# One more of 26 embedding features read by one-hot matmul in place of a gather, in a recommendation tower

## The chip, the cores and the metric

The kernel runs on one core of a Trainium2 chip. The metric is the time of one execution in device microseconds (us), smaller is better. Engines are named as in the profile: PE (TensorE), DVE (VectorE), ACT (ScalarE), POOL (GpSimd) and SP (SyncE, which only issues transfers).

## The reference

512 samples each have a dense vector of 128 numbers and 26 ids, one for each embedding table. Each id picks a row of 128 numbers from its table. The 27 vectors of a sample are multiplied with one another, the 351 products of different pairs and the dense vector feed a tower of three layers:

```
e = stack([tbl_f[ids[:, f]] for f in range(26)])            # 512 x 26 x 128
all_emb = concatenate([bottom[:, None, :], e], axis=1)      # 512 x 27 x 128
z = einsum('bfd,bgd->bfg', all_emb, all_emb)[upper triangle]  # 512 x 351
h = relu(concatenate([z, bottom], 1) @ W_top1 + b_top1)     # 512 x 512
h = relu(h @ W_top2 + b_top2)                               # 512 x 256
y = h @ W_top3                                              # 512 x 1
```

Table 0 has 125,000 rows. Tables 6, 8, 12 to 15, 21 and 23 have 12,500, tables 4, 9, 10, 11, 17, 24 and 25 have 1,250, and the ten others have 1,000. All numbers are float32.

## The kernel before, in words

The samples are split into four tiles of 128 (t = 0 to 3). The kernel needs every vector transposed, with the 128 numbers of a vector on the partitions, in a tile `embT`. There are two ways into it.

**Gathered features.** `GATHER` holds 16 features. For each tile and feature POOL issues one indirect transfer (L369) that reads 128 rows of a table into `emb`, which holds two tiles (t % 2). POOL issues all 64 of them in one run, tile after tile, and waits only before tiles 2 and 3 for the transposes that free its buffer. PE transposes each feature with one instruction (L521), in batches given by `_cuts` (L51): slots 0 to 3, 4 to 7, 8 to 10, 11 to 14, and 15 alone, so five batches of 4, 4, 3, 4 and 1 features for a tile. A batch is written ("turn", t, n). PE waits at a batch (L517) until all its gathers have landed, and (L519) until the copy of the batch two before it has freed one of the two PSUM banks. ACT or DVE then copies the batch to `embT` (L242). `TAKERS` (L88) names who: ACT for all batches ahead of the last one-hot table, afterwards ACT for even n and DVE for odd n.

**One-hot features.** `ONEHOT` holds ten features, those with tables of 1,000 rows. Such a table lies as 125 partitions x 8 rows (`OP`, `ORS`), and all 512 samples are looked up at once. SP loads the ids as a broadcast (L326, 256 KB) and the table (L320 or L332 by way of `load_rows`, 512 KB) into one of three buffers. From table 3 on it waits first (L325) for DVE to have finished with the table three before. ACT makes a second copy of the ids less one (L381) and the upper part of the table in two halves (L396). DVE compares ids with row numbers, two rows of the table in one instruction (L464, four a table), and subtracts the upper part from the table (L469). PE then accumulates over the 8 rows with the upper part (L503) and over the 8 rows with the lower part (L508), 16 matmuls of 512 columns. `upper_sb`, `lower_sb` and `hot` have two buffers each. DVE starts table i when PE has finished table i - 2 (L456), ACT likewise (L388). The result of two tables, a pair, lies in one of three PSUM pairs (`pair_ps`), and ACT copies it to `embT` (`pair_out`, L399 to L414). The last pair is copied in two pieces, tile 0 first, and each piece counts up `hot_out`. Five pairs, so six counts.

**The order of the work** is written out by hand in `steps()` (L65). PE, ACT and DVE all follow the list `STEPS`. First come the ten tables with eight batches between them: batches 0 to 4 of tile 0 and 0 to 2 of tile 1, one after each table from the second to the ninth. After table 9 (the tenth, counted from 0) come turn (1, 3) and turn (1, 4). Then come the grams: `gram(t, h)` is 64 matmuls (L538) that multiply the features of a sample with one another, in two halves a tile. ACT and DVE copy the result to `z_sb` (L255), DVE merges it (L262 to L266), and the three layers follow (L543, L560, L602, L610), mixed with the batches of tiles 2 and 3. The first gram waits for `hot_out` to reach `NPAIRS` and for the batches of tile 0 (L223 to L232). The second one waits for `NPAIRS + 1` (L529).

SP's queue is: the ids of the gathers, tables 0 to 4, the dense vectors `bot_sb`, tables 5 to 9, and right behind them the weights: `w1p_sb` (768 KB), `w1b_sb` (256 KB), `w2_sb` (512 KB) and `small_sb`. The rows of a feature in `embT` are slots, and the weights of layer 1 are laid out on the host to match (`pair_place`).

Of the kernel before, what the change touches and what calls it, by code (L numbers as in the profile page):

```python
# [21 lines left out]
H1, H2 = 512, 256  # L22
C1, C2 = H1 // P, H2 // P

ONEHOT = [1, 2, 3, 5, 7, 16, 18, 19, 20, 22]
GATHER = [f for f in range(26) if f not in ONEHOT]
NO = len(ONEHOT)
NG = len(GATHER)
# [6 lines left out]
for _n, _s in enumerate(HOT_SLOTS):  # L35
    SLOTS[_s] = ONEHOT[_n] + 1
ROWS = [*range(NF), CUT, CUT + 1, NF - 1, NF - 1, CUT + 1]
# [2 lines left out]
PAIR_ROWS = {0: [(CUT, 2, (0, 1)), (NF, 2, (0, 1)), (NF + 4, 1, (1,))], 1: [(NF - 2, 2, (0, 1)), (NF + 2, 2, (1, 1))]}  # L40

OP = 125
ORS = [8] * 10
OR = max(ORS)
HALF_OF = [r // 2 for r in ORS]
BEFORE = [sum(ORS[:i]) for i in range(NO + 1)]
NPAIRS = (NO + 1) // 2
# [17 lines left out]
def steps():  # L65

    hot = [("hot", i) for i in range(NO)]
    turn = [[("turn", t, n) for n in range(NBT)] for t in range(T)]
    gram = [[("gram", t, h) for h in range(NH)] for t in range(T)]
    l1 = [[("l1", t, g) for g in range(2)] for t in range(T)]  # L70
    l2, l3 = ([(layer, t) for t in range(T)] for layer in ("l2", "l3"))
    early = turn[0] + turn[1][:3]
    out = hot[:2]
    for n, x in enumerate(hot[2:]):
        out += early[n:n + 1] + [x]
    out += early[NO - 2:] + turn[1][3:]
    out += [gram[0][0], turn[2][0], gram[0][1], gram[1][0], turn[2][1], *l1[0], gram[1][1], turn[2][2], l2[0]]
    out += [turn[2][3], l1[1][0], turn[2][4], l3[0], gram[2][0], l1[1][1], turn[3][0], gram[2][1], l2[1]]
    out += [turn[3][1], l1[2][0], l3[1], turn[3][2], l1[2][1], turn[3][3], turn[3][4]]
    return out + [*gram[3], ("bottom", T - 1), l2[2], ("last", T - 1), l3[2], l2[3], l3[3]]  # L80


STEPS = steps()

L1_ENDS = [("l1", t, 1) for t in range(T - 1)] + [("last", T - 1)]
# [30 lines left out]
def tower(nc, bottom, ids, ids_t, tbls, hot_tbls, w1p, w1b, w2, small, out):  # L116
# [5 lines left out]
    with ctx:  # L122
# [195 lines left out]
        def _(sp):  # L318
            def load_rows(a, r0, r1, table, landed):
                sp.dma_start(tbl_sb[:, a, r0:r1, :], table[:, r0:r1, :]).then_inc(landed, 16)  # L320

            def load_table(i):
# [5 lines left out]
                if i == 0:  # L328
                    load_rows(a, 0, HALF_OF[0], table, first_in)
                    load_rows(a, HALF_OF[0], ORS[0], table, tbl_in[a])  # L330
                else:
                    load_rows(a, 0, ORS[i], table, tbl_in[a])  # L332

# [18 lines left out]
        def _(pool):  # L352
            pool.memset(ident[:], 0.0).then_inc(ident_zero, 1)

            pool.iota(row_i[:, 0], pattern=[[1, OR]], base=0, channel_multiplier=ORS[0]).then_inc(const_set, 1)
            pool.iota(row_i[:, 1], pattern=[[1, OR]], base=0, channel_multiplier=OR).then_inc(const_set, 1)
# [315 lines left out]
```

## Time and profile before

| | us |
|---|---|
| three runs | 107.23 (median), 105.41, 109.1 |
| the profiled execution, its own time | 106.44 |
| its span, first to last instruction | 104.6 |
| PE, POOL, DVE, ACT busy in the span | 94.4, 65.4, 70.5, 59.1 |

The span is what the views of the trace cover, and their times count from its start. The 1.84 us between the span and the execution's own time lie outside it. The one granted clock of the core, as a mean over the span, is 0.982 of full speed.

### The profile page before, as it was taken

The numbers are of one execution on the slowest core, as the hardware profiler recorded it, in microseconds if no ns is written. First come the engines' busy times: TensorE is split into PE (matmuls) and PEld (weight loads), VectorE is DVE, ScalarE is ACT, GpSimd is POOL, SyncE is SP. The second block draws the span as 40 slices with busy tenths as digits, with TensorE's granted clock in tenths as the row PEclk, the third lists the DMA queues.
The fourth block names the chain that finished last, engine by engine and source line by source line (L and its number), as shares of the span: only waits on it lengthen the run. The fifth ranks groups of instructions, "written<-read, shape, count | busy, mean of one in ns | idle before, by whom it ended". The sixth has DMA issues, their size and how long they took to land.

```text
span 104.6 us, 2463 instructions
## 1 busy us (share of the span) xinstructions
PE 94.4 (90%) x964; PEld 78.6 (75%) x964; DVE 70.5 (67%) x158; ACT 59.1 (56%) x139; POOL 65.4 (63%) x73
## 2 busy tenths in 40 slices
PE   5999999799999993799999969979999697998982
PEld 2358887588888881688889969978999676997970
DVE  6999999699999999840028896491366804198210
ACT  4066649987886994421088972372386342196221
POOL 5777777787777777777777777777777770000000
PEclk9999999999999999669999999999999999999999
DMA  1789798968886999922222212122212210000000
GB/s 45 219 307 393 189 305 234 332 265 262 192 297 258 211 294 392 277 76 50 50 55 52 56 50 56 50 58 66 56 52 55 52 50 25 0 6 0 3 6 1
DMA packets 6334, 14.12 MB, mean 135 GB/s; under 512 B 1713, under 2 KB 2225, under 8 KB 6322
## 3 DMA queue, kind: packets, MB, share of 16 engines
q1 hardware_dynamic: 4274, 9.76, 29.5%
q0 software_dynamic: 2048, 4.20, 14.4%
q8 instruction: 8, 0.13, 0.5%
q14 instruction: 4, 0.03, 0.1%
HBM read 13.95 MB, written 0.00 MB: 133 GB/s over the span
## 4 chain that ended last, share of the span: by engine, by line
PE 41%; POOL 24%; DVE 14%; DMA 9%; issue 9%; ACT 1%; DVEq 0%
POOL emb L369 24%; PE gram_ps L538 12%; DVE z_sb L255 10%; PE mlp_ps L560 8%; DMA emb<-in_tbl_dram,ids_sb 7%; PE gram_ps L503 5%; PE turn_ps L521 4%; PE gram_ps L508 3%; PE mlp_ps L543 2%; PE mlp_ps L610 2%; PE mlp_ps L602 2%; DMA ids_sb<-in_ids_dram 2%; DVE z_sb L262 2%; PE turn_ps L583 1%; PE mlp_ps L583 1%
## 5 line engine op out<-in xcount | busy, mean ns | idle before, releaser
L369 POOL DMA_INDIRECT emb<-in_tbl_dram,ids_sb x64 | 64.0, 999 | 20.1 <-issue 19.2
L464 DVE TENSOR_SCALAR hot<-ids_bc,row_f 125x1024 fp32r<-125x1024 int32 x38 | 26.8, 763 | 0.0
L255 DVE COPY z_sb<-gram_ps 32x128 f32<-32x128 f32 (+1 forms) x64 | 17.0, 266 | 11.9 <-PE gram_ps L538 9.4
L255 ACT COPY z_sb<-gram_ps 32x128 f32<-32x128 f32 (+1 forms) x64 | 15.7, 245 | 9.7 <-PE gram_ps L538 8.3
L503 PE MATMUL gram_ps<-hot,upper_sb 125*128 125x512 f32 x64 | 18.2, 431 | 0.0
L538 PE MATMUL gram_ps<-embT 128*64 128x56 f32 x512 | 16.2, 223 | 1.0 <-ACT embT L242 0.8
L538 PEld LDWEIGHTS gram_ps<-embT 128*64 128x64 f32 x512 | 15.5, 138 | 2.1 <-ACT embT L242 1.2
L508 PE MATMUL gram_ps<-hot,lower_sb 125*128 125x512 f32 x64 | 16.0, 391 | 0.0
L503 PEld LDWEIGHTS gram_ps<-hot,upper_sb 125*128 125x128 f32 x64 | 12.7, 206 | 2.7
L242 ACT COPY embT<-turn_ps 128x512 f32<-128x512 f32 (+2 forms) x15 | 8.7, 582 | 10.2 <-PE turn_ps L521 10.1
L508 PEld LDWEIGHTS gram_ps<-hot,lower_sb 125*128 125x128 f32 x64 | 12.0, 189 | 2.8 <-DVE lower_sb L469 0.3
L469 DVE TENSOR_TENSOR lower_sb<-tbl_sb,upper_sb 125x1024 fp32r<-125x1024 f32 (+1 forms) x12 | 12.3, 1037 | 1.9 <-ACT upper_sb L396 1.9
L521 PE MATMUL turn_ps<-ident,emb 128*128 128x128 f32 x64 | 10.4, 281 | 3.0 <-DMA emb<-in_tbl_dram,ids_sb 3.0
L396 ACT CAST upper_sb<-tbl_sb 125x512 fp32r<-125x512 f32 x20 | 11.5, 624 | 2.5 <-DMA tbl_sb<-in_hot_tables_dram 2.4
L560 PE MATMUL mlp_ps<-z_sb,w1p_sb 128*128 128x128 f32 x72 | 10.2, 278 | 2.2 <-DVE z_sb L266 2.2
L411 ACT COPY embT<-gram_ps 128x1024 f32<-128x1024 f32 (+3 forms) x8 | 9.1, 1215 | 5.1 <-PE gram_ps L508 5.1
L521 PEld LDWEIGHTS turn_ps<-ident,emb 128*128 128x128 f32 x64 | 7.5, 140 | 5.1 <-DMA emb<-in_tbl_dram,ids_sb 3.8
L560 PEld LDWEIGHTS mlp_ps<-z_sb,w1p_sb 128*128 128x128 f32 x72 | 9.0, 192 | 2.7 <-DVE z_sb L262 2.7
L381 ACT ACTIVATE ids_bc<-ids_bc 125x512 int32<-125x512 int32 x10 | 6.3, 635 | 4.5 <-DMA ids_bc<-in_ids_t_dram 4.5
L602 PE MATMUL mlp_ps<-h_sb,w_sb 128*128 128x128 f32 x64 | 8.0, 278 | 0.0
L242 DVE COPY embT<-turn_ps 128x512 f32<-128x512 f32 x5 | 3.5, 705 | 6.5 <-PE turn_ps L521 6.4
L602 PEld LDWEIGHTS mlp_ps<-h_sb,w_sb 128*128 128x128 f32 x64 | 7.5, 192 | 0.3 <-ACT h_sb L293 0.2
(50 smaller groups left out, 70.3 us busy)
## 6 DMA issues: line engine op xcount, KB each, us to landing
tbl_sb<-in_hot_tables_dram SPq DMA_DIRECT2D x9, 512.0 KB, 6.0
ids_bc<-in_ids_t_dram SPq DMA_DIRECT2D x10, 256.0 KB, 4.7
emb<-in_tbl_dram,ids_sb POOLq DMA_INDIRECT x64, 4.4
w1p_sb<-in_w_pairs_dram SPq DMA_DIRECT2D x1, 768.0 KB, 7.5
tbl_sb<-in_hot_tables_dram SPq DMA_DIRECT2D x2, 256.0 KB, 4.9
w_sb<-in_W_top_dram SPq DMA_DIRECT2D x1, 512.0 KB, 10.2
bot_sb<-in_bottom_t_dram SPq DMA_DIRECT2D x1, 256.0 KB, 7.6
w1b_sb<-in_w_bottom_dram SPq DMA_DIRECT2D x1, 256.0 KB, 9.1
```

The source lines that it names most:

```text
L242: copy(dst, src).then_inc(turn_out[TAKERS[u]], 1)
L255: last = copy(dst.rearrange("p w b (k q) -> p w b k q", k=2), own)
L369: pool.indirect_dma_start(emb[:, t % 2, s, :], None, tbls[f], bass.IndirectOffsetOnAxis(ids_sb[:, t, f:f + 1], 0))\
L396: nc.scalar.copy(upper_sb[0:OP, b, r:r + n], tbl_sb[0:OP, a, r:r + n])\
L464: nc.vector.tensor_scalar(hot[0:OP, b, r:r + 2, :], ids_bc[0:OP, a, :, :], rows[0:OP, r:r + 1], None, ALU.is_equal).then_inc(hot_ready, 2)
L469: nc.vector.tensor_tensor(lower_sb[0:OP, b, r:r + step], tbl_sb[0:OP, a, r:r + step], upper_sb[0:OP, b, r:r + step].bitcast(fp32), ALU.sub ...
L503: nc.tensor.matmul(bank, upper_sb[0:OP, b, r, :], hot[0:OP, b, r, :], start=(r == 0), stop=False)
L508: last = nc.tensor.matmul(bank, lower_sb[0:OP, b, r, :], hot[0:OP, b, r, :], start=False, stop=(r == ORS[i] - 1))
L521: last = nc.tensor.transpose(turn_ps[u % NBANK][:, (s - s0) * P:(s - s0 + 1) * P], emb[:, t % 2, s, :], ident[:])
L538: last = nc.tensor.matmul(out, own.rearrange("p j s -> p (j s)"), windows, start=True, stop=True)
L560: last = nc.tensor.matmul(h1_place(t)[c], w1p_sb[:, b, c * P:(c + 1) * P], z_sb[:, t % 2, 0, b, :, :].rearrange("p j q -> p (j q)"), start ...
L602: last = nc.tensor.matmul(place[m], w2_sb[:, c, m * P:(m + 1) * P], h1_sb[:, c, :], start=(c == 0), stop=(c == C1 - 1))
```

## The change

Feature 24 moves from `GATHER` to `ONEHOT`, where it is table 10, the last. Its table has 1,250 rows and so lies as 125 partitions x 10 rows. With that the constants shift: 11 one-hot tables in 6 pairs, the last pair with one table; 15 gathered features, in batches of 4, 4, 3, 3 and 1; `OR`, the row count of the buffers, is 10. Turn (1, 3) moves ahead of the last one-hot table in the list of steps.

```diff
-ONEHOT = [1, 2, 3, 5, 7, 16, 18, 19, 20, 22]
+ONEHOT = [1, 2, 3, 5, 7, 16, 18, 19, 20, 22, 24]
 GATHER = [f for f in range(26) if f not in ONEHOT]
...
-ORS = [8] * 10
+ORS = [8] * 10 + [10]
 OR = max(ORS)
...
-    early = turn[0] + turn[1][:3]
+    early = turn[0] + turn[1][:4]
     out = hot[:2]
     for n, x in enumerate(hot[2:]):
         out += early[n:n + 1] + [x]
-    out += early[NO - 2:] + turn[1][3:]
+    out += early[NO - 2:] + turn[1][4:]
```

## Rows read from the trace of the kernel before

**Rows 1.** The page: busy time of the engines, and the chain that ended last.

```profile
PE 94.4 (90%) x964; PEld 78.6 (75%) x964; DVE 70.5 (67%) x158; ACT 59.1 (56%) x139; POOL 65.4 (63%) x73
...
PE 41%; POOL 24%; DVE 14%; DMA 9%; issue 9%; ACT 1%; DVEq 0%
```

**Rows 2.** The page's costliest groups: transposes of gathered features; at the end, idle time.

```profile
L521 PE MATMUL turn_ps<-ident,emb 128*128 128x128 f32 x64 | 10.4, 281 | 3.0 <-DMA emb<-in_tbl_dram,ids_sb 3.0
```

**Rows 3.** Timeline of PE: start, duration of the merged instructions, [idle before].

```profile
19.92 0.66 PE L521 MATMUL turn_ps<-ident,emb 128*128 128x128 f32 x4 [0.64 <-DMA emb<-in_tbl_dram,ids_sb]
...
24.08 0.49 PE L521 MATMUL turn_ps<-ident,emb 128*128 128x128 f32 x3
24.32 2.08 PE L503 MATMUL mlp_ps<-hot,upper_sb 125*128 125x512 f32 x8
26.25 1.98 PE L508 MATMUL mlp_ps<-hot,lower_sb 125*128 125x512 f32 x8
28.06 0.60 PE L521 MATMUL turn_ps<-ident,emb 128*128 128x128 f32 x4
28.42 2.08 PE L503 MATMUL mlp_ps<-hot,upper_sb 125*128 125x512 f32 x8
...
38.19 1.98 PE L508 MATMUL gram_ps<-hot,lower_sb 125*128 125x512 f32 x8
42.51 0.80 PE L521 MATMUL turn_ps<-ident,emb 128*128 128x128 f32 x4 [2.34 <-DMA emb<-in_tbl_dram,ids_sb]
42.96 3.62 PE L503 MATMUL gram_ps<-hot,upper_sb 125*128 125x512 f32 x8
46.42 1.98 PE L508 MATMUL gram_ps<-hot,lower_sb 125*128 125x512 f32 x8
...
52.22 0.71 PE L521 MATMUL turn_ps<-ident,emb 128*128 128x128 f32 x5
53.11 2.08 PE L538 MATMUL gram_ps<-embT 128*64 128x56 f32 x64 [0.18 <-issue]
```

**Rows 4.** Windows: PE, PEld, DVE, ACT, POOL busy; granted clock, DMA share, GB/s.

```profile
40.00:42.50 2.50, 0.17 (x1) 0.00 (x0) 2.50 (x4) 1.06 (x1) 1.92 (x2) 1.00 1.02 370
42.50:46.40 3.90, 3.89 (x12) 3.20 (x13) 2.79 (x4) 1.73 (x3) 2.99 (x3) 0.56 0.57 168
...
53.10:88.90 35.80, 32.81 (x552) 30.26 (x552) 20.64 (x68) 20.05 (x68) 25.05 (x27) 1.00 0.21 53
```

**Rows 5.** Three single gathers, by start: duration (ns), then start to landing (us).

```profile
L369 POOL DMA_INDIRECT emb<-in_tbl_dram,ids_sb x1: 947/947/947, 29.6 to 29.6; - x1
DMA to landing us min/median/max: 5.9/5.9/5.9
...
L369 POOL DMA_INDIRECT emb<-in_tbl_dram,ids_sb x1: 942/942/942, 33.5 to 33.5; - x1
DMA to landing us min/median/max: 6.7/6.7/6.7
...
L369 POOL DMA_INDIRECT emb<-in_tbl_dram,ids_sb x1: 1021/1021/1021, 34.7 to 34.7; - x1
DMA to landing us min/median/max: 7.7/7.7/7.7
```

**Rows 6.** Timeline of SP's transfer issues around 34 us.

```profile
33.52 0.33 SPq L326 DMA_DIRECT2D ids_bc<-in_ids_t_dram  x1
...
34.36 0.43 SPq L342 DMA_DIRECT2D w1p_sb<-in_w_pairs_dram  x1
```

**Rows 7.** Timeline of DVE: tables 8 and 9.

```profile
37.31 2.85 DVE L464 TENSOR_SCALAR hot<-ids_bc,row_f 125x1024 fp32r<-125x1024 int32 x4
40.09 1.21 DVE L469 TENSOR_TENSOR lower_sb<-tbl_sb,upper_sb 125x1024 fp32r<-125x1024 f32 x1
41.22 2.85 DVE L464 TENSOR_SCALAR hot<-ids_bc,row_f 125x1024 fp32r<-125x1024 int32 x4
```

**Rows 8.** Groups by form, ACT: copies to `embT` of 128x256 and 128x128.

```profile
L411 ACT COPY embT<-gram_ps 128x256 f32<-128x256 f32 x1 | 0.6, 593 | 3.2 <-PE gram_ps L508 3.2
...
L242 ACT COPY embT<-turn_ps 128x128 f32<-128x128 f32 x4 | 1.7, 413 | 3.9 <-PE turn_ps L521 3.9
```

## The prediction

> **What bounds the kernel now.** I read the page first. PE is busy for 94.4 of 104.6 us, and the chain that ended last gives PE 41% and POOL 24% of the span [rows 1]. So PE is close to being the bound all the way, and somewhere it hangs on the gathers that POOL issues. The group of the transposes says for how long: PE stood idle for 3.0 us ahead of them, all of it for gathered rows [rows 2]. The timeline of PE says where. The 3.0 us are two stalls, 0.64 us at turn (0, 1) and 2.34 us at turn (1, 1), which starts at 42.51 [rows 3]. Behind the one-hot tables no batch waits for its gathers.
>
> The second stall costs more than it shows. Matmuls of a table follow one another by 1.93 us for the eight with the upper part (24.32 to 26.25) and 1.81 us for the eight with the lower part (26.25 to 28.06) [rows 3]. The lower part of table 7 starts at 38.19, so PE is free at 40.00, and turn (1, 1) could have started there: 2.51 us lost. The four transposes then take 0.45 us (42.51 to 42.96) where turn (0, 3) took 0.36 (28.06 to 28.42), and the next eight matmuls 3.46 us (42.96 to 46.42) in place of 1.93 [rows 3]. The granted clock in this stretch is 0.56 of full speed, so most of it ran at 1.2 GHz instead of 2.4 [rows 4]. Stall and low clock together are 2.51 + 0.09 + 1.53 = 4.13 us. The stall of 0.64 us was followed by no such loss.
>
> Why the gather was late: the last of turn (1, 1) is the gather of 34.73, the 24th that POOL starts, and it took 7.7 us to land, against 5.9 for the one of 29.58 [rows 5]. Just ahead of it SP had issued table 9 (from 33.52), and right behind that the weights, from 34.36 [rows 6]: 768 KB for the table with its ids and 1,536 KB of weights, while the transfers moved 370 GB/s at a DMA share of 1.02 [rows 4].
>
> **What the change adds on PE.** Table 10 has 10 rows, so 20 matmuls. Sixteen take 3.74 us (24.32 to 28.06), four more at 1.81 / 8 = 0.226 us each make 4.65 us [rows 3]. It stands on PE's path in full.
>
> **What it removes and moves on PE.** One transpose a tile goes. A batch of three takes 0.24 us (24.08 to 24.32), one of four 0.36, so 0.12 us a tile [rows 3]; before the first gram that is turn (0, 3) and turn (1, 3). At present turns (1, 3) and (1, 4) stand behind the last table and cover ACT's copy of the last pair: from the end of the table at 52.22 to the first gram at 53.11 are 0.89 us [rows 3]. Afterwards only one transpose stands there. ACT's first piece has one feature in place of two, 128x128 in place of 128x256. I take 0.41 us, the 413 ns of the batch copy of that size, in place of 593 ns [rows 8]; so 0.89 - 0.18 = 0.71 us. Turn (1, 3) comes on top with 0.24 us, outside that cover. Sum before the first gram, without any stall: +4.65 + 0.24 + 0.71 - 0.89 - 0.12 = +4.59 us.
>
> **The stall at turn (1, 1).** POOL has one gather less ahead of tile 1, so the last gather of turn (1, 1) is now the 23rd, the one that starts at 33.48. Also, SP's next issue after table 9 is now table 10, and that waits at L325 until DVE has finished table 7. DVE starts the compares of table 8 at 37.31 [rows 7], so table 10 and the weights queued behind it start about 3.9 us later than the weights did, at 37.4. In the kernel before the gather of 33.48 took 6.7 us, to 40.15, with the weights beside it. Without them the nearest row is that of 29.58, which started as a table load was issued: 5.9 us [rows 5], to 39.4. PE reaches turn (1, 1) at 40.00 - 0.12 = 39.88. I expect no stall, hence no low clock: -4.13 us. The bounds are 39.4 (0.5 us to spare) and 40.15 (0.3 us of stall).
>
> **The burst meets the next batch.** Now turn (1, 2) is the one at risk. Its last gather is the 26th, started at 37.38 with the train of POOL as it is, just as SP sends table 10 with its ids (640 + 256 KB) and the 1,536 KB of weights. In the kernel before the gather in that position was the one of 33.48: 6.7 us. The table is 128 KB larger, 0.35 us at 370 GB/s. So it lands at 37.38 + 6.7 + 0.35 = 44.4. PE comes to it at 39.88 + 0.36 + 3.74 = 43.98. Stall: 0.4 us, too short, by the one of 0.64 us, to lose the clock. Bounds: landing after 5.9 us, no stall; after 7.7 + 0.35 us, at 45.4, 1.4 us of stall.
>
> At this place the Trainium skill, DMA: Bandwidth & Descriptors, section Queues, rings and completion order, says that each transfer engine takes turns between the queue rows that have work, a packet at a time. By that rule a gather would share with SP's queue instead of standing behind all of it, and the depth of SP's backlog would matter little: the gather would land as beside a table load alone, there would be no stall at turn (1, 2), and the sum below would be 0.4 us less. The 6.7 and 7.7 us against 5.9 [rows 5] speak for some effect of the backlog, and I keep the 0.4.
>
> **The other engines.** POOL issues 60 gathers in place of 64. Its train ends earlier, which nothing waits for in the stretch of the grams. DVE gets five compares and one subtraction more. A table costs it 3.91 us now (37.31 to 41.22), 1.13 of which (40.09 to 41.22) are the subtraction [rows 7]. For ten rows: 5 x 0.70 + 1.25 x 1.13 = 4.9 us. DVE begins table 9 at 41.22 and table 10 at 45.1, and is through at 50.1. PE finishes table 9 at 44.4 + 0.24 + 3.74 = 48.4, turn (1, 3) at 48.6, and the upper part of table 10 at 50.9, where it first needs the subtraction. So DVE is 0.8 us ahead: its work costs nothing as long as turn (1, 1) doesn't hold ACT up; without a stall at turn (1, 2) it is 0.4. If DVE lost its lead, the excess would be paid one for one, up to about 0.5 us. ACT gets a copy of ids, two larger halves and one copy of a single feature more, some 3 us, but it is idle between its steps. Its copy of ids waits for the new broadcast (issued at 37.4, so in about 43), and behind it on ACT only the copy of turn (1, 2) is queued, which is not due before 44.6. The weights land about 4 us later, before 51, and their first user is layer 1 behind 60 us.
>
> **The grams.** From 53.1 to 88.9 PE is busy for 32.8 of 35.8 us [rows 4] and its gaps are waits for the copies and merges of ACT and DVE, which the change leaves. Turn (3, 3) with three features is copied 0.2 us sooner by DVE, ahead of gram (3, 0), which waits for it: -0.2 us. The transposes that go elsewhere lie beside such waits or give 0.1.
>
> **Sum.** +4.59 - 4.13 + 0.4 - 0.2 = +0.7 us. The profiled execution took 106.44 us, so 107.1. The median of the runs is 107.23, 0.8 above the profiled one; as the stall and the clock that go are just what may differ between runs (they spread from 105.4 to 109.1), I don't add that.
>
> **Rivals.**
> 1. *The stall moves to turn (1, 2), with the low clock.* The burst delays the 26th gather as it delayed the 24th: landing at 45.4, 1.4 us of stall, and the clock falls again for 0.09 + 1.53 us. For: the same pattern stands in the trace. Against: 0.64 us of idle had no such effect, and 1.4 may be too short as well. Time: 106.44 + 4.59 - 4.13 - 0.2 + 1.4 + 1.6 = 109.7, slower. It decides from about 1 us of stall on.
> 2. *Turn (1, 1) still waits.* The gather of 33.48 is as slow as its neighbour, 7.7 us, whatever SP does, and lands at 41.2: 1.3 us of stall in place of 2.5, at full clock. 107.1 + 1.3 = 108.4. For: 6.7 us in the trace. Against: the weights no longer compete.
> 3. *The gathers pace the kernel.* POOL is 24% of the chain [rows 1], and four gathers fewer at 0.94 + 0.30 us are 5.0 us. If PE's work after 53 were paced by POOL too, the end would come at 101.4 us. Against: no batch there waits for a landing [rows 2, 3]. A milder form, in which runs of the kernel before commonly lose more than the profiled one (up to 109.1) and the changed one doesn't, gives some 2% of gain over the median.
> 4. *The change doesn't take the gathers off the path at all*, and the full 4.59 is paid: 111. Only with a stall as long as before.
>
> **How the numbers follow.** Forecast 60%, rival 1 20%, rival 2 8%, rival 3 with its milder form 9%, rival 4 3%. Slower by over 2%, which is about what a measurement of this kernel can tell from no change, are rivals 1 and 4 and a part of the forecast's own spread (its bound of 1.4 us of stall): 0.25. Faster by over 2% is rival 3 and a little of the spread of runs: 0.12. The rest, 0.63, is within 2%. The forecast's own range, by the bounds of the landings and the spread of runs, is 106.0 to 108.2. The wide one reaches into rivals 1 and 3: 105.0 to 109.8.
>
> **What would show it.** PE's timeline: turn (1, 1) near 39.9 with no idle time before it, turn (1, 2) near 44.4 with 0 to 0.5, no stretch of low clock before the first gram, that one near 53.8 in place of 53.11, and from there the same distance to the end, 0.2 less. SP's weights issued from about 38.3 instead of 34.36. Twenty matmuls for table 10 in 4.65 us. The prediction is wrong if a stall of over 1 us stands at any batch, if DVE's subtraction of table 10 ends PE's wait, or if the span behind the first gram changes by over 0.5 us.

## The result, and the profile after

| | median us | lowest | highest | runs |
|---|---|---|---|---|
| before | 107.09 | 105.18 | 109.1 | 10 |
| changed | 107.12 | 106.92 | 108.74 | 10 |

The ratio of the changed kernel to the one before is 1.0157, with a 95% interval of 1.0093 to 1.0222: it is slower, by 0.9 to 2.2%, and whether by more than 2% stays open. The ratio is taken without the runs that lie over 1.5% above the fastest of their own kernel, and of the ten runs of before only four are within that (105.18 to 106.5), so it compares the changed kernel with before at its best. The medians over all runs are equal. The sum of the prediction, 107.1, met the median of the changed kernel. That it did so to 0.02 us is luck, as the runs of that kernel spread over 1.8 us and the profiled one took 107.91. What the sum was set against, an execution of before at 106.44, was not what the kernel before can do.

The page of the changed kernel, whose profiled execution took 107.91 us, busy time and chain, to be read against [rows 1]:

```profile
PE 97.5 (92%) x980; PEld 80.1 (75%) x980; DVE 74.4 (70%) x163; ACT 60.6 (57%) x144; POOL 63.3 (60%) x69
...
PE 62%; DVE 14%; POOL 8%; DMA 8%; issue 5%; ACT 1%; DVEq 0%
```

PE's share of the chain went from 41 to 62%, POOL's from 24 to 8%. The timeline of PE, against [rows 3]:

```profile
20.89 0.66 PE L521 MATMUL turn_ps<-ident,emb 128*128 128x128 f32 x4 [0.85 <-DMA emb<-in_tbl_dram,ids_sb]
...
39.05 1.98 PE L508 MATMUL gram_ps<-hot,lower_sb 125*128 125x512 f32 x8
40.87 0.60 PE L521 MATMUL turn_ps<-ident,emb 128*128 128x128 f32 x4
41.23 2.09 PE L503 MATMUL gram_ps<-hot,upper_sb 125*128 125x512 f32 x8
43.16 1.98 PE L508 MATMUL gram_ps<-hot,lower_sb 125*128 125x512 f32 x8
45.06 0.55 PE L521 MATMUL turn_ps<-ident,emb 128*128 128x128 f32 x3
...
49.35 2.54 PE L503 MATMUL mlp_ps<-hot,upper_sb 125*128 125x512 f32 x10
51.73 2.44 PE L508 MATMUL mlp_ps<-hot,lower_sb 125*128 125x512 f32 x10
54.00 0.27 PE L521 MATMUL turn_ps<-ident,emb 128*128 128x128 f32 x1
54.67 2.08 PE L538 MATMUL gram_ps<-embT 128*64 128x56 f32 x64 [0.40 <-issue]
```

Turn (1, 1) starts at 40.87, 1.82 us behind the start of the lower part of table 7, so without a wait. Turn (1, 2) comes at 45.06, 0.09 us later than it could. Table 10 takes 49.35 to 54.00, the 4.65 us of the prediction. From its end to the first gram are 0.67 us (0.71 was expected). From there to the end of the span are 51.4 us, 51.5 before. Two windows, against [rows 4], show the full clock where it was 0.56, and the burst of transfers now between 42.5 and 46.4:

```profile
40.00:42.50 2.50, 2.50 (x15) 2.07 (x14) 2.50 (x4) 1.43 (x2) 1.89 (x3) 1.00 0.93 160
42.50:46.40 3.90, 3.90 (x20) 3.03 (x19) 3.90 (x6) 2.56 (x6) 2.98 (x4) 1.00 1.01 396
```

The first gram is at 54.67, where 53.8 was expected. Turn (0, 1) already starts 0.97 us later (20.89 against 19.92), long before anything that the change adds to PE, and that covers the difference. The first gathers scatter: the gather of 8.75 took 2.26 us on POOL, that of 8.67 before 1.56 us. The weights were issued from 38.92, 0.6 us later than expected.

DVE's part of table 10 is through well before PE needs it at 51.73:

```profile
49.15 1.48 DVE L469 TENSOR_TENSOR lower_sb<-tbl_sb,upper_sb 125x1280 fp32r<-125x1280 f32 x1
```

So the profile bears out the working of the changed kernel. The question left is the kernel before: why taking away its stall, read as 4.13 us, does not gain 4.13 us.

### The profile page after: what moved, and what is told of

The parts are those of the page before. It is cut to its first block, busy times and chain, and to the rows that moved or that the text cites. A ratio compares the mean times of both kernels' runs of the same rounds, so it can differ in the third digit from the quotient of the medians.

```text
span 106.1 us, 2509 instructions
## 1 busy us (share of the span) xinstructions
PE 97.5 (92%) x980; PEld 80.1 (75%) x980; DVE 74.4 (70%) x163; ACT 60.6 (57%) x144; POOL 63.3 (60%) x69
## 4 chain that ended last, share of the span: by engine, by line
PE 62%; DVE 14%; POOL 8%; DMA 8%; issue 5%; ACT 1%; DVEq 0%
PE gram_ps L538 12%; DVE z_sb L255 10%; PE gram_ps L503 9%; PE gram_ps L508 9%; POOL emb L369 8%; PE mlp_ps L560 8%; DMA emb<-in_tbl_dram,ids_sb 6%; PE mlp_ps L503 6%; PE mlp_ps L508 6%; PE turn_ps L521 5%; PE mlp_ps L543 2%; PE mlp_ps L610 2%; PE mlp_ps L602 2%; DVE z_sb L262 2%; DMA ids_sb<-in_ids_dram 2%
## 5 line engine op out<-in xcount | busy, mean ns | idle before, releaser
L369 POOL DMA_INDIRECT emb<-in_tbl_dram,ids_sb x60 | 61.9, 1031 | 18.8 <-issue 17.1
L464 DVE TENSOR_SCALAR hot<-ids_bc,row_f 125x1024 fp32r<-125x1024 int32 x43 | 30.3, 763 | 0.0
L503 PE MATMUL gram_ps<-hot,upper_sb 125*128 125x512 f32 x64 | 17.0, 405 | 0.2 <-DVE hot L464 0.2
L469 DVE TENSOR_TENSOR lower_sb<-tbl_sb,upper_sb 125x1024 fp32r<-125x1024 f32 (+2 forms) x13 | 13.7, 1067 | 0.6 <-ACT upper_sb L396 0.6
L396 ACT CAST upper_sb<-tbl_sb 125x512 fp32r<-125x512 f32 (+1 forms) x22 | 13.0, 641 | 2.0 <-DMA tbl_sb<-in_hot_tables_dram 1.9
L503 PEld LDWEIGHTS gram_ps<-hot,upper_sb 125*128 125x128 f32 x64 | 11.3, 188 | 3.4 <-issue 0.5
L242 ACT COPY embT<-turn_ps 128x512 f32<-128x512 f32 (+2 forms) x16 | 9.3, 582 | 5.8 <-PE turn_ps L521 5.7
L411 ACT COPY embT<-gram_ps 128x1024 f32<-128x1024 f32 (+1 forms) x7 | 8.3, 1256 | 4.9 <-PE gram_ps L508 4.9
L381 ACT ACTIVATE ids_bc<-ids_bc 125x512 int32<-125x512 int32 x11 | 7.0, 641 | 6.0 <-DMA ids_bc<-in_ids_t_dram 6.0
L294 DVE TENSOR_SCALAR h_sb<-mlp_ps,small_sb 128x128 f32<-128x128 f32 x7 | 2.2, 347 | 7.3 <-PE mlp_ps L560 5.1
```

Of the source, the lines that this page charges most:

```text
L242: copy(dst, src).then_inc(turn_out[TAKERS[u]], 1)
L369: pool.indirect_dma_start(emb[:, t % 2, s, :], None, tbls[f], bass.IndirectOffsetOnAxis(ids_sb[:, t, f:f + 1], 0))\
L396: nc.scalar.copy(upper_sb[0:OP, b, r:r + n], tbl_sb[0:OP, a, r:r + n])\
L464: nc.vector.tensor_scalar(hot[0:OP, b, r:r + 2, :], ids_bc[0:OP, a, :, :], rows[0:OP, r:r + 1], None, ALU.is_equal).then_inc(hot_ready, 2)
L469: nc.vector.tensor_tensor(lower_sb[0:OP, b, r:r + step], tbl_sb[0:OP, a, r:r + step], upper_sb[0:OP, b, r:r + step].bitcast(fp32), ALU.sub ...
L503: nc.tensor.matmul(bank, upper_sb[0:OP, b, r, :], hot[0:OP, b, r, :], start=(r == 0), stop=False)
```

## The experiments

Theory A, from the prediction: the stall at turn (1, 1), with its low clock, is what stands between the kernel before and PE's path. The rivals are that the gathers set the end as well (theory B in the later runs), that the weights have nothing to do with the landing, and that the spread of before comes from elsewhere.

| run | median us | lowest to highest | median of before beside it | ratio to before, interval |
|---|---|---|---|---|
| before again | 107.43 | 105.12 to 108.81 | 107.3 | 1.0016, 0.9948 to 1.0083 |
| weights late | 107.26 | 106.15 to 108.61 | 107.3 | 1.0127, 1.0035 to 1.0218 |
| 60 gathers, PE as before | 103.08 | 102.77 to 103.73 | 107.3 | 0.977, 0.9708 to 0.9831 |
| changed, weights first | 108.86 | 108.28 to 109.47 | 107.3 | 1.032, 1.0247 to 1.0393 |
| 2 gathers less, tiles 2, 3 | 106.12 | 103.37 to 108.47 | 107.26 | 0.9847, 0.9687 to 1.0007 |
| 2 gathers less, tiles 0, 1 | 104.06 | 102.67 to 104.9 | 107.26 | 0.9807, 0.9635 to 0.9979 |
| changed, table of 8 rows | 106.27 | 105.77 to 106.96 | 107.26 | 1.0072, 1.0024 to 1.0121 |
| half hot | 105.78 | 105.0 to 106.5 | 107.26 | 1.0016, 0.9957 to 1.0076 |
| batches one later | 106.04 | 105.36 to 107.36 | 106.57 | 1.0089, 1.0029 to 1.015 |
| changed, order back | 107.09 | 106.76 to 107.97 | 106.57 | 1.0206, 1.0111 to 1.0301 |
| half hot, order back | 105.11 | 104.6 to 106.25 | 106.57 | 0.9967, 0.9922 to 1.0012 |

A third look at before, a single run of 107.08 us, is told below.

### Before, again

No edit.

> The kernel before, unchanged, for more runs with their span and granted clock. Theory A (the profiled execution of before, at 106.44 us, was one with the low clock, and the runs at 105.2 to 105.5 are those in which the stall at turn (1, 1) did not bring it): runs near 105.2 have a mean granted clock of about 1.0, runs at 106.4 and above one of about 0.98 or lower, and the distance is 1.3 to 1.7 us, the loss read in the trace. Rival (the spread comes from the early transfers, before turn (0, 1), and the clock is low in all of them): clock 0.98 in every run, whatever its time.

Of the 82 runs of before that were timed in this experiment and beside all of them, 27 show a mean granted clock of about 0.984 and have a median of 107.87 us. The 55 others, at about 1.00, have a median of 106.27 but reach from 104.46 to 108.66. So the runs with the low clock are 1.6 us longer, the waits that bring it included, but it doesn't explain the spread. Theory A falls for that part.

A part of the spread lies outside the span. From the span to the execution's own time it is 1.76 to 3.17 us in these 82 runs, over 2 us in 39 of them, with the low clock or without. In all 66 runs of the changed kernel, its variants, the half-hot versions and the kernel with 60 gathers it is 1.75 to 1.93. No run shows what this time is. By the spans, the median of before is 105.15 us and that of the changed kernel 105.5.

The trace of this run, of 108.81 us, has seven waits for gathers, 5.0 us in all, and the last of them stand where the prediction said that no batch waits. PE's timeline there:

```profile
87.70 0.66 PE L521 MATMUL turn_ps<-ident,emb 128*128 128x128 f32 x4 [0.60 <-DMA emb<-in_tbl_dram,ids_sb]
89.06 0.33 PE L521 MATMUL turn_ps<-ident,emb 128*128 128x128 f32 x1 [0.71 <-DMA emb<-in_tbl_dram,ids_sb]
```

And the window behind them, with the columns of [rows 4]:

```profile
90.00:93.40 3.40, 3.40 (x78) 3.40 (x78) 0.40 (x2) 0.40 (x2) 0.00 (x0) 0.59 0.02 5
```

The low clock of this run came behind the waits for the last gathers, in the last grams, and not at turn (1, 1). There it waited only 0.72 us:

```profile
42.44 0.66 PE L521 MATMUL turn_ps<-ident,emb 128*128 128x128 f32 x4 [0.72 <-DMA emb<-in_tbl_dram,ids_sb]
```

The start of the batch hardly differs from the 42.51 of the first profile. PE's arrival does: it began turn (1, 0) at 37.47 here and at 35.92 there, as here it had waited longer at batches of tile 0 (1.11 and 0.55 us against 0.64). At full clock, the first gram came at 51.46, 1.65 us ahead of the first profile's 53.11.

### The weights issued later

```diff
+            sp.wait_ge(lower_ready, 16)
             sp.dma_start(w1p_sb[:], w1p).then_inc(w1_in, 16)
```

> Before, with one wait more on SP: the weights are issued only when DVE has finished table 7, as in the changed kernel, some 3.9 us later. Theory A (the weights behind table 9 make the 24th gather late): it lands after about 5.9 us, at 40.6, the stall at turn (1, 1) falls from 2.5 to about 0.6 us and the low clock goes: 103.0 us if the base is 106.4, and 2 us under the fast runs of before, ratio 0.98. Rival (packets of the two queues take turns, so the weights cost the gather nothing, and the landing is late for another reason): stall and time as before, ratio 1.00.

PE's timeline:

```profile
39.36 1.98 PE L509 MATMUL gram_ps<-hot,lower_sb 125*128 125x512 f32 x8
41.17 0.60 PE L522 MATMUL turn_ps<-ident,emb 128*128 128x128 f32 x4
...
53.71 0.66 PE L522 MATMUL turn_ps<-ident,emb 128*128 128x128 f32 x4 [1.24 <-DMA emb<-in_tbl_dram,ids_sb]
...
58.95 0.66 PE L522 MATMUL turn_ps<-ident,emb 128*128 128x128 f32 x4 [0.70 <-DMA emb<-in_tbl_dram,ids_sb]
...
87.06 0.66 PE L522 MATMUL turn_ps<-ident,emb 128*128 128x128 f32 x4 [0.82 <-DMA emb<-in_tbl_dram,ids_sb]
...
88.26 0.33 PE L522 MATMUL turn_ps<-ident,emb 128*128 128x128 f32 x1 [0.55 <-DMA emb<-in_tbl_dram,ids_sb]
```

The stall at turn (1, 1) is gone (39.36 + 1.81 = 41.17), as theory A expected. The time is not: the median stayed (107.26 against 107.3). What was won at 41 was given back at turns (2, 0), (2, 1), (3, 3) and (3, 4), 3.3 us of waits for gathers, and behind the last two the clock fell to 0.59 of full speed from 90 to 94 us. Five of the six runs show that low clock (0.983 or 0.984 as a mean), the sixth took 106.15 us. The stall had hidden a second bound.

### Fewer gathers, all of PE's work

```diff
                     for s in range(s0, s1):
+                        if s == 14:
+                            continue
                         f = GATHER[s]
...
-                pe.wait_ge(gathered[t][n], 16 * (s1 - s0))
+                pe.wait_ge(gathered[t][n], 16 * (s1 - s0 - (s0 <= 14 < s1)))
...
-                                               emb[:, t % 2, s, :], ident[:])
+                                               emb[:, t % 2, 13 if s == 14 else s, :], ident[:])
```

> Before, with the gather of feature 24 left out in every tile; its transpose takes the rows of the feature ahead of it, so PE, ACT and DVE do all their work and only POOL has 60 gathers in place of 64. SP is as before. Theory A: the last gather of turn (1, 1) starts 1.3 us sooner and lands about 1 to 2.3 us sooner, stall 0.2 to 1.5 us, no low clock: 103 to 104 us. Rival (the burst of weights decides the landing, whenever the gather starts in it): lands at about 42 as before, ratio 1.00. Rival (POOL's train paces the grams too): 4 us and more are gained, the stretch behind the first gram gets shorter than 51.5 us.

This kernel leaves out the look-up of feature 24. 103.08 us: four gathers fewer, with nothing added, take 4.2 us off the median, but only 2.3%, some 2.4 us, off the best runs of before. The trace keeps a wait of 0.74 us at turn (1, 1) and has none behind the first gram, so PE's path is the bound here. The changed kernel, with the same 60 gathers, is 4.0 us above this one (107.12 against 103.08). That is table 10 on PE's path, for which the prediction had 4.59 us less 0.2 in the grams; this run's own wait at turn (1, 1), 0.7 us, makes up about the rest.

### The changed kernel with the weights first

```diff
-            for i in range(5, NO):
+            for i in range(5, NO - 1):
                 load_table(i)
             sp.dma_start(w1p_sb[:], w1p).then_inc(w1_in, 16)
...
             sp.dma_start(small_sb[:], small).then_inc(small_in, 16)
+            load_table(NO - 1)
```

> The changed kernel with SP's weights issued ahead of table 10, so where they were before, right behind table 9. Theory A (the change frees turn (1, 1) mainly by starting its last gather sooner, the weights add 0.8 us to it): that gather lands 6.7 us after its start, a stall of 0.3 us at turn (1, 1), ratio to the changed kernel 1.00 to 1.005. Rival (the later weights are what frees it): a stall of over 1 us at turn (1, 1), with or without low clock, 1 to 3 us longer than the changed kernel.

108.86 us, more than theory A allowed. The stall at turn (1, 1) is 0.5 us. Another part is new: the ids of table 10, issued at 38.12, stand behind the weights on SP's queue. Timelines of ACT, DVE and PE:

```profile
46.91 0.63 ACT L382 ACTIVATE ids_bc<-ids_bc 125x512 int32<-125x512 int32 x1 [3.33 <-DMA ids_bc<-in_ids_t_dram]
...
47.68 3.56 DVE L465 TENSOR_SCALAR hot<-ids_bc,row_f 125x1024 fp32r<-125x1024 int32 x5 [1.79 <-ACT ids_bc L382]
...
52.69 2.55 PE L509 MATMUL mlp_ps<-hot,lower_sb 125*128 125x512 f32 x10 [0.28 <-DVE lower_sb L470]
```

ACT waits for them, DVE waits for ACT, and PE waits for DVE: the lead of DVE that the prediction put at 0.4 to 0.8 us is gone once table 10 comes late. The order on SP's queue in the change is the better one.

### Two gathers less, late or early

The same edit as with 60 gathers, with the condition `t >= 2` in one kernel and `t < 2` in the other; each leaves out the look-up of feature 24 in two tiles.

> Before, with the gather of feature 24 left out in tiles 2 and 3 only (its transpose takes the neighbour's rows), so nothing changes up to the first gram, and POOL's train ends two gathers, 2.6 us, sooner. Theory B (the kernel before has two bounds that end within 1 us of each other: PE's path, and POOL's train, whose last landing is followed by 16 to 17 us of work that can't be moved up): the waits for gathers behind the first gram go, as they stand in the second trace of before at turns (2, 0), (3, 3) and (3, 4), and with them the low clock in the last grams. The slowest runs get faster by 2 to 3 us, the median falls from 107.3 to about 105.5, the fastest runs stay near 104 to 105 by the stall at turn (1, 1). Rival (only the stall at turn (1, 1) counts, theory A of the first runs): median and spread as before, ratio 1.00.

> Before, with the gather of feature 24 left out in tiles 0 and 1 only. Every later gather starts 1.3 (turn (1, 1)) or 2.6 us sooner, and PE does all its work. Theory B: both bounds are relieved, the last gather starts at about 82.6 and would allow an end at 101.3, so PE's path of 101.0 to 101.5 sets the span: the same 103.1 us as with all four left out. Rival (each gather left out is worth 1 us, since the train paces everything): 105.2 us, half of the gain.

With nothing changed ahead of the first gram, two gathers less in tiles 2 and 3 moved the median by 1.1 us and the lowest run by 1.6 (103.37 against 104.95). The interval against the best runs of before just includes 1 (1.0007), so this run alone leans towards the end of POOL's train as a bound and does not prove it. In its trace no batch waits for gathers at turns (3, 3) and (3, 4). Turn (2, 0), whose gathers all stand ahead of those left out, still waits 1.10 us, where theory B expected no wait. The slowest runs stayed (108.47, with the low clock), so its story of the spread is not complete. Two gathers less in tiles 0 and 1 gave 3.2 us, between the two expectations: in its trace the train binds once more, at turn (3, 4):

```profile
86.22 0.33 PE L523 MATMUL turn_ps<-ident,emb 128*128 128x128 f32 x1 [0.61 <-DMA emb<-in_tbl_dram,ids_sb]
```

### The batches one table later, and a third look at before

```diff
-    early = turn[0] + turn[1][:3]
-    out = hot[:2]
-    for n, x in enumerate(hot[2:]):
+    early = turn[0] + turn[1][:2]
+    out = hot[:3]
+    for n, x in enumerate(hot[3:]):
         out += early[n:n + 1] + [x]
-    out += early[NO - 2:] + turn[1][3:]
+    out += early[NO - 3:] + turn[1][2:]
```

> Before, with the same work, 64 gathers and no table 10, but each batch of tiles 0 and 1 put one table later in the hand-written order, so that its gathers have about 4 us more time. Theory B (POOL's train is the second bound): the stalls at turns (0, 1) and (1, 1) and the low clock behind them go, the first gram starts near 49, and most of that is given back in waits for gathers behind it: the last landing sets the end, span 103 to 104.5 at the median, a time of 105 to 106.3 us. Rival, theory A (only the stall at turn (1, 1) and its clock stand between the kernel and PE's path): the span falls to PE's path of 101 us, the time to 103.

> The kernel before once more, for a profile in which it is at its fast end (105 to 105.6 us, clock 1.00). Theory B: its span of 103.1 to 103.5 shows a stall at turn (1, 1) of at most 1.5 us without the low clock, and the last gather starts near 84.5, 0.6 us sooner than in the first profile. If the profile is at the slow end again, it shows waits for gathers behind the first gram, as the second trace did.

With the batches later the median is 106.04 us and that of the spans 103.9, within what theory B gave and 3 us above what theory A gave. No batch ahead of the last table waits for gathers. The test is not quite clean: three batches now stand together behind the last table, and turn (1, 4) waits 1.62 us for ACT's copies. But the end is set by the gathers all the same. POOL's last gather, from the timeline of the kernel with the batches later:

```profile
84.11 0.94 POOL L369 DMA_INDIRECT emb<-in_tbl_dram,ids_sb  x1 [0.30 <-issue]
```

From that of the third look at before:

```profile
86.21 0.94 POOL L369 DMA_INDIRECT emb<-in_tbl_dram,ids_sb  x1 [0.30 <-issue]
```

And from that of the changed kernel:

```profile
81.72 0.95 POOL L369 DMA_INDIRECT emb<-in_tbl_dram,ids_sb  x1 [0.30 <-issue]
```

The spans are 103.2, 105.3 and 106.1 us. From the start of the last gather to the end that is 19.1, 19.1 and 24.4 us. In the kernel with two gathers less in tiles 0 and 1 it is again 19.1 (83.61 to 102.7). So in all three traces in which the last gather binds and the clock holds, the end is 19.1 us behind its start. The changed kernel has 5.3 us to spare there and is bound by PE alone.

The third look did not come out at the low end (107.08 us, clock 1.00), and shows how before looks between its extremes. PE's timeline:

```profile
20.71 0.66 PE L521 MATMUL turn_ps<-ident,emb 128*128 128x128 f32 x4 [1.19 <-DMA emb<-in_tbl_dram,ids_sb]
...
42.62 0.66 PE L521 MATMUL turn_ps<-ident,emb 128*128 128x128 f32 x4 [1.36 <-DMA emb<-in_tbl_dram,ids_sb]
...
55.30 0.66 PE L521 MATMUL turn_ps<-ident,emb 128*128 128x128 f32 x4 [1.57 <-DMA emb<-in_tbl_dram,ids_sb]
...
60.37 0.65 PE L521 MATMUL turn_ps<-ident,emb 128*128 128x128 f32 x4 [0.54 <-DMA emb<-in_tbl_dram,ids_sb]
...
88.78 0.33 PE L521 MATMUL turn_ps<-ident,emb 128*128 128x128 f32 x1 [0.56 <-DMA emb<-in_tbl_dram,ids_sb]
```

Five waits for gathers, 5.2 us, spread over the whole span. In the first profile the same 19.1 us would lead from the last gather, started at 85.13, to 104.2, and the span was 104.6: PE, with its stall and the low clock, came out 0.4 us behind the gathers. That is why no late wait was to be seen there. Its own rows say nearly the same. The last gather, its time to landing, and the transposes of turns (3, 3) and (3, 4) on PE:

```profile
85.13 0.94 POOL L369 DMA_INDIRECT emb<-in_tbl_dram,ids_sb  x1 [0.30 <-issue]
...
DMA to landing us min/median/max: 2.6/2.6/2.6
...
87.44 0.71 PE L521 MATMUL turn_ps<-ident,emb 128*128 128x128 f32 x5
```

The last gather landed at 87.7, and its transpose, the last of these five, started at 87.9.

### Table 10 with 8 rows

```diff
-ORS = [8] * 10 + [10]
+ORS = [8] * 11
...
-        hot_tables[:OP, BEFORE[i]:BEFORE[i + 1]] = _np.asarray(inputs[f"tbl_{f}"]).reshape(OP, ORS[i], D)
+        hot_tables[:OP, BEFORE[i]:BEFORE[i + 1]] = _np.asarray(inputs[f"tbl_{f}"]).reshape(OP, -1, D)[:, :ORS[i]]
```

> The changed kernel with only 8 of the 10 rows of table 10 (ids in the last two rows of a partition find nothing, so that part of the look-up is left out): 16 matmuls, four compares, a smaller subtraction and load. Theory (PE's path is the only bound of the changed kernel, nothing covers the table): 4 matmuls x 0.226 = 0.9 us less than the changed kernel, so 106.2 against 107.1 us. Rival (DVE or ACT set the pace at the last table): 1.1 us or more less, DVE's own saving of 0.70 + 0.3 us. Rival (the gathers pace it): no gain.

This kernel leaves out a fifth of the look-up of feature 24. 106.27 against 107.12, 0.85 us for four matmuls: PE's path, one for one. The rival of 1.1 us is only 0.25 us away in time, but in the trace of the changed kernel PE doesn't wait for DVE at table 10. Here turn (1, 2) waits 0.63 us for its gathers.

### The order of turn (1, 3)

```diff
-    early = turn[0] + turn[1][:4]
+    early = turn[0] + turn[1][:3]
...
-    out += early[NO - 2:] + turn[1][4:]
+    out += early[NO - 2:] + turn[1][3:]
```

> The changed kernel with turn (1, 3) behind the last table again, as it stood before (one edit of the change undone). Theory: turn (1, 3) then lies beside ACT's copy of the last table, the first gram comes 0.24 us sooner: 106.9 against 107.1 us. Rival (its copy, now by DVE and later, holds the third batch behind it, turn (2, 0), or gram (1, 0)): no gain or a loss of up to 0.5 us.

107.09 against 107.12. The trace has turns (1, 3) and (1, 4) together at 53.04 and the first gram at 53.72, 0.68 us later, so PE wins the 0.24 us there, but a difference of that size is not resolved in the times. This edit of the change is worth nothing that can be measured.

### A version between the two

```diff
+HS = GATHER.index(24)
+HOT_SLOTS.append(TURN_SLOTS[HS])
+HT = 2
...
+COLS = [B] * 10 + [HT * P]
...
+def batch(t, n):
+    s0, s1 = BATCHES[n]
+    return s0, s1 - (t < HT and s0 <= HS < s1)
```

The one-hot work of table 10 runs over `COLS[10]` = 256 columns; POOL, the transposes and their copies skip feature 24 in tiles 0 and 1 by `batch`.

> A version between the two: feature 24 goes by one-hot matmul for tiles 0 and 1 only (20 matmuls with 256 columns in place of 512) and by gather for tiles 2 and 3; 62 gathers. The whole result is computed. Theory B: the train is 2.6 us shorter, so it no longer binds, and PE pays only for half the columns: about 2.3 to 2.8 us for the matmuls, if 256 columns take 0.115 to 0.14 us each. PE's path is 101.1 + 2.6 = 103.7, the time 105.5 us: 1.6 under the changed kernel, 1.8 under the median of before, and equal to its fastest runs. Rival (with 256 columns the weight load of 0.19 us sets the pace, 20 x 0.19 = 3.8 us): 106.7 us.

> The version with feature 24 by matmul for tiles 0 and 1 only, and with turn (1, 3) behind the last table: both edits together. Theory: 0.2 us under the 105.8 of that version. Rival: no gain, as with the whole table, or a loss of up to 0.5 us.

105.78 and 105.11 us, each 1.5 us under the median of before beside it (107.26 and 106.57); so no gain by the order is resolved here either. The ten matmuls of either part, from PE's timeline of the first of the two:

```profile
50.05 1.44 PE L515 MATMUL mlp_ps<-hot,upper_sb 125*128 125x256 f32 x10
51.33 1.36 PE L520 MATMUL mlp_ps<-hot,lower_sb 125*128 125x256 f32 x10
```

Ten of the upper part take 1.28 us, 0.128 us each, where those of 512 columns take 0.238 in the changed kernel (49.35 to 51.73): half the columns cost a little over half, and the rival with 0.19 us each did not come. PE pays some 2.5 us in place of 4.65, and the train is two gathers shorter. This beats the changed kernel by more than 1 us and the median of before by 1.4%; against the best runs of before it is equal (0.9967, 0.9922 to 1.0012).

## Why the prediction was right and where it was wrong

- **What the change adds on PE: right.** 4.65 us for the table as summed, 0.67 us in place of 0.71 to the first gram; the four left-out matmuls gave 0.85 us of 0.9.
- **The stall at turn (1, 1) goes: right, with both causes.** The changed kernel has no wait there. The landing shows the two causes. As long as the 24th gather is its last and the weights stand right behind table 9, turn (1, 1) starts at 42.44 to 42.62 (before three times, and two gathers less in tiles 2 and 3), 7.2 to 7.8 us behind that gather's start. One gather fewer ahead of it, with the weights as they were, gives 40.97 (60 gathers) and 41.15 (weights first). Later weights alone let the 24th gather land after 4.7 us, at 39.9. One slip: 37.4 lies 3.9 us behind the issue of table 9, not behind that of the weights, for which "What would show it" has the right 38.3; they came at 38.92.
- **The burst at turn (1, 2): the landing right, the wait 0.3 us smaller.** In the changed kernel's trace the 26th gather started at 37.99, 0.61 us later than assumed, and PE was free at 44.97, 0.99 us later. Turn (1, 2) started at 45.06, at most 7.07 us behind the gather, where 7.05 were assumed. In the table of 8 rows and in the first half-hot version the same gather took 7.3 and 7.7 us, with waits of 0.63 and 0.77 us at full clock, so rival 1 did not come. The prediction drew from the rule of the Trainium skill, DMA: Bandwidth & Descriptors, section Queues, rings and completion order (each transfer engine takes turns between the queue rows), that the gather would land as beside a table load alone and that there would be no stall. These landings do not bear that out; whether the engines take turns, no run here shows.
- **DVE, ACT and SP: right.** No wait of note for them. DVE ended table 10 at 50.6, 1.1 us ahead of PE in place of 0.8; the lead is thin, as the weights-first kernel shows.
- **The grams: mis-sized.** 51.43 us behind the start of the first gram against 51.49, 0.06 saved in place of 0.2.
- **The sum's term of -4.13 us: this is the step that failed.** It was read from one execution and set against the kernel before as if taking the stall away were a gain of that size. Two things were missed. First, under "What bounds the kernel now", "Behind the one-hot tables no batch waits for its gathers" was true of that trace only because PE arrived 0.4 us behind the gathers. POOL's train was a second bound, and removing the stall without shortening the train gave nothing (weights late, 107.26 against 107.3). Second, the size belongs to that execution. The batch starts near 42.5 in every trace of before, so the stall is as long as PE is early: 2.34 us with the low clock in the first profile, 0.72, 1.36 and 1.12 us at full clock in the three other traces with the same work up to there. What the runs showed in its place: taking four gathers away is worth 2.4 us against the best runs of before and 4.2 us against the median, and table 10 costs 4.0 us on top of that. The changed kernel is therefore 1.6% above before at its best and level with its median.
- **Rival 3, that the gathers pace the kernel, was dismissed on the wrong ground.** Its mechanism, with 9% together with its milder form, holds for before. Its price of 101.4 us was wrong since the table puts PE above it. Its milder form expected a gain over the median; there was none (107.12 against 107.09), and the runs of before without the loss are the ones that the changed kernel falls behind.

Still open: why POOL's last gather starts between about 83.6 and 86.4 us in different runs of before, and what the time outside the span is. 83.6 is an estimate, 102.7 us of span of the best runs of before less 19.1, if the gathers bind there too. The traces show single gathers of 1.5 to 2.3 us among those of 0.94 to 1.02, mostly in the first 22 us; no experiment took their cause apart.

## What to carry to other kernels

Before a stall is priced, follow the other engine's train to its own last instruction and see how far PE stands behind its landing: here 0.2 to 0.4 us were left under a stall of 4.1. Two bounds that end together hide each other, and an edit that relieves one and loads the other should be sized to land between them; the half-hot version, with half the table's cost and two gathers fewer, is 1.3 us under the changed kernel and no better than the best runs of before. Where a kernel's runs spread by over 4%, one profiled execution is one draw, and a gain read from its stalls has to be compared with its shortest runs as well.

## What the runs showed of the hardware

- The granted clock fell to its lower level also behind several short waits close together: in the trace of before again, 0.60, 0.71 and 0.46 us of idle PE with little work between were followed by a window at 0.59 of full speed, and so were 0.82 and 0.55 us in that of the weights issued later. The 0.64 us of the first profile alone, and 0.77 us in that of the half-hot version, were not.
- Matmuls of 256 fp32r columns, each with a new weight load of 128 columns, follow one another by 0.128 us in the upper part and 0.120 in the lower; those of 512 columns by 0.238 and 0.227.
- An indirect transfer of 128 rows landed 7.2 to 7.7 us after its start with 768 KB of table and ids and 1,536 KB of weights issued around it, 4.7 us with the weights issued later, and 2.4 to 2.6 us at the end of the train, with nothing beside it.
- A transfer of 256 KB that SP issued behind 1,536 KB of weights let its user wait until 46.91, 8.8 us after its issue at 38.12.
